# The setup of a gated delta-rule kernel: log1p in another form, and four things in another order

**Profiler page.** One profiled execution on the slowest core, in us unless ns is written; L12 is line 12 of the kernel. 1 busy time (PEld: TensorE's weight loads), 2 busy tenths in 40 slices (PEclk: granted clock), 3 DMA queues, 4 the chain that ended last, 5 costly groups with the idle time before them and its releaser, 6 DMA issues.

```text
span 2711.2 us, 71108 instructions
## 1 busy us (share of the span) xinstructions
PE 2630.7 (97%) x23972; PEld 2304.5 (85%) x23972; DVE 2242.5 (83%) x4904; ACT 2246.5 (83%) x7476; POOL 2018.6 (74%) x1823
## 2 busy tenths in 40 slices
PE   5799999999999999999999999999999999998998
PEld 4688888888888888888888888888888888886886
DVE  6788888888888888888888888888888888886453
ACT  4688888888888888888888888888888888887675
POOL 3487787777877777778778777787777877776664
PEclk8999999999999999999999999999999999998999
DMA  6222222222222222223222222222222222320010
GB/s 214 91 96 93 83 103 73 103 95 81 95 85 91 97 80 96 102 72 105 82 93 95 73 102 93 83 96 85 89 104 71 104 85 83 128 75 32 18 46 32
DMA packets 77957, 238.82 MB, mean 88 GB/s; under 512 B 8480, under 2 KB 23712, under 8 KB 61472
## 3 DMA queue, kind: packets, MB, share of 16 engines
q1 hardware_dynamic: 77600, 234.26, 24.4%
HBM read 221.12 MB, written 13.11 MB: 86 GB/s over the span
## 4 chain that ended last, share of the span: by engine, by line
PE 90%; DVE 3%; ACT 3%; issue 2%; POOL 1%; DMA 0%; SPq 0%; DVEq 0%; ACTq 0%; POOLq 0%
PE pj L1337 26%; PE pj L1492 9%; PE tr L1344 9%; PE g L1384 8%; PE st L1446 5%; PE op L1466 4%; PE op L1467 4%; PE st L1476 4%; PE st L1453 3%; PE g L1519 3%; PE bk L1405 2%; PE bk L1416 2%; PE bk L1419 2%; PE pj L1519 1%; PE bk L1436 1%
## 5 line engine op out<-in xcount | busy, mean ns | idle before, releaser
L1002 DVE SCALAR_TENSOR_TENSOR conv<-pj,cw,conv 128x511 f32<-128x511 f32 (+2 forms) x1152 | 846.9, 744 | 50.0 <-ACT conv L688 35.9
L1337 PE MATMUL pj<-xt,w_hi 128*128 128x512 f32 x2048 | 684.6, 416 | 0.0
L494 POOL TENSOR_TENSOR kq<-kq,cum 128x512 f32<-128x512 f32 x256 | 441.8, 1745 | 0.0
L1337 PE MATMUL pj<-xt,w_lo 128*128 128x512 f32 x1024 | 404.5, 395 | 0.0
L523 POOL TENSOR_TENSOR inv<-inv,x 128x512 f32<-128x512 f32 x128 | 148.6, 1161 | 334.3 <-ACT inv L747 334.3
L1337 PEld LDWEIGHTS pj<-xt,w_hi 128*128 128x128 f32 x2048 | 348.6, 190 | 46.1
L688 ACT ACTIVATE conv<-pj,cw 128x512 f32<-128x512 f32 x384 | 266.1, 693 | 119.1 <-PE pj L1337 109.1
L1079 DVE TENSOR_TENSOR y<-bk,mask 128x256 f16<-128x256 f32 x512 | 216.3, 422 | 170.0 <-PE bk L1405 163.7
L530 POOL TENSOR_TENSOR attn<-attn,part 128x512 f32<-128x512 f32 x256 | 327.4, 1279 | 0.0
L707 ACT ACTIVATE squares_out<-tr 128x128 bf16<-128x128 f32 x1024 | 273.6, 299 | 45.9 <-PE tr L1344 45.9
L1492 PE MATMUL pj<-wo,yt 128*128 128x256 f32 x1024 | 284.9, 401 | 1.5 <-DVE yt L1132 1.1
(11 more groups left out here) (265 smaller groups left out, 7884.3 us busy)
## 6 DMA issues: line engine op xcount, KB each, us to landing
xt<-xt_scratch SPq DMA_DIRECT2D x126, 1024.0 KB, 4.8
decay<-decay_scratch SPq DMA_DIRECT2D x128, 256.0 KB, 5.3
cum<-cumdecay_scratch SPq DMA_DIRECT2D x128, 256.0 KB, 5.5
w_raw<-in_w_heads SPq DMA_DIRECT2D x16, 512.0 KB, 6.9
xt_scratch<-xt SPq DMA_DIRECT2D x8, 512.0 KB, 3.8
x_in<-in_x SPq DMA_DIRECT2D x8, 512.0 KB, 4.1
out<-kq SPq DMA_DIRECT2D x16, 256.0 KB, 2.3
kq<-in_x SPq DMA_DIRECT2D x6, 512.0 KB, 5.5
```

Of the source, the lines that this page charges most:

```text
L494: last = nc.gpsimd.tensor_tensor(part, part, of(cum, p)[:, :], ALU.mult)
L1002: nc.vector.scalar_tensor_tensor(out=conv[:, i, j:SEQ], in0=pj[:, i % 2, 0:SEQ - j], scalar=cw[:, i, p // NSEQ, TAPS - 1 - j:TAPS - j], in ...
L1337: last = nc.tensor.matmul(pj[:, i % 2, :], w[:, kt, cols], x_[:, kt, :], start=(n == 0), stop=(n == 3 * KT - 1))
```

**Starting point.**

| what | value |
|---|---|
| median of 3 runs | 2712.16 us (2711.93 to 2714.58) |
| the profiled execution's own time | 2713.0 us |
| its span | 2711.2 us |
| PE, DVE, ACT, POOL busy | 97%, 83%, 83%, 74% of the span |
| granted TensorE clock, mean | 0.991 |
| granted clock at 20 to 30, 30 to 40, 40 to 50 us | 1.00, 0.76, 0.90 |
| mean DMA share in the same three stretches | 0.97, 0.89, 0.79 |
| transposes of the third sequence | 21.39 to 22.43 us |
| last gate logits end, first step of the gates starts | 49.5 us |
| TensorE idle between the K projection and the first Q transposes | 52.3 to 72.5 us |

**Task.**

```python
beta = sigmoid(x @ Wb)                       # per token and head
dt   = softplus(x @ Wa + dt_bias)
g    = dt * -exp(A_log)
# scan over tokens: M = M * exp(g); M += k (x) (v - k M) * beta; o = q M
```

**Modification.** log1p was 2 artanh(e / (2 + e)), a reciprocal and a series in the square; it becomes a polynomial of degree 9 in e. The reciprocal of beta's denominator moves from the end of the gates to behind the last K tap of the first pair. The issues of seven constant loads (tap weights, norm weight, masks, four copies of the identity; 0.67 MB) move from behind the export of the second sequence to behind that of the fifth. TensorE transposes the eighth sequence behind the logits of the seventh instead of ahead of them.

```diff
+LOG1P = (0.9999999960142667, -0.4999991418623003, 0.3333027580097012, -0.24957348520927403,
+         0.1969246205719124, -0.1535329897539316, 0.10684573502615037, -0.05775950728544647,
+         0.020277965701800738, -0.003338774638639126)
...
                 export_xt(i)
-                if i == 1:
+                if i == 4:
                     for dst, src in ((cw[:, :, :, :], conv_w), (nw[:, :], norm_w), (mask[:, :], masks)):
                         sp.dma_start(dst, src).then_inc(consts_in, DMA)
...
-                then(nc.vector.tensor_scalar(ta, tb, 2.0, None, ALU.add))
-                then(nc.vector.reciprocal(ta, ta))
-                then(nc.vector.tensor_tensor(tb, tb, ta, ALU.mult))
-                then(nc.vector.tensor_tensor(ta, tb, tb, ALU.mult))
-                then(nc.vector.tensor_scalar(td, ta, 1.0 / 17, None, ALU.mult))
-                for n in (15, 13, 11, 9, 7, 5, 3):
-                    then(nc.vector.scalar_tensor_tensor(out=td, in0=td, scalar=1.0 / n, in1=ta, op0=ALU.add, op1=ALU.mult))
-                then(nc.vector.scalar_tensor_tensor(out=td, in0=td, scalar=1.0, in1=tb, op0=ALU.add, op1=ALU.mult))
-                nc.vector.scalar_tensor_tensor(out=td, in0=td, scalar=2.0, in1=al, op0=ALU.mult, op1=ALU.add).then_inc(soft_ready, 1)
+                then(nc.vector.tensor_scalar(td, tb, LOG1P[-1], None, ALU.mult))
+                for coefficient in LOG1P[-2::-1]:
+                    then(nc.vector.scalar_tensor_tensor(out=td, in0=td, scalar=coefficient, in1=tb, op0=ALU.add, op1=ALU.mult))
+                nc.vector.tensor_tensor(td, td, al, ALU.add).then_inc(soft_ready, 1)
...
                 nc.vector.tensor_tensor_scan(td, tb, tc, 0.0, ALU.mult, ALU.add).then_inc(decay_ready, 1)
+
+            def beta_reciprocal():
                 nc.vector.reciprocal(bl, bl).then_inc(beta_math, 1)
...
                 convolve(K, 3, a)
+                if a == 0:
+                    beta_reciprocal()
...
-                if i + 1 < NSEQ:
+                if i + 2 < NSEQ:
                     turn_x(i + 1)
                 gate_logits(i)
+                if i + 2 == NSEQ:
+                    turn_x(i + 1)
```

**Predicted.** After the first 84 us TensorE is busy nearly throughout and the pair loop keeps its own pace, so an earlier start carries through whole. The gains 4.6 + 2.9 + 4.5 = 12.0 us give 2700 us, range 2696 to 2705.5.

**Outcome.** Run time stayed within half a per cent, down by 0.46%.

The kernel takes 2700.74 us (median of 6 runs, 2696.54 to 2702.06) against 2712.22 us before (6 runs, 2711.8 to 2714.58). The ratio is 0.9954 with an interval of 0.9944 to 0.9964, so 11.5 us by the medians. The profiled execution has a span of 2696.6 us, 14.6 us less than the one of before.

What follows compares the result with a forecast made beforehand.

Steps and rivals of the forecast that it cites:

- forecast sum of 12.0 us: Setup: 4.6 us from log1p, 2.9 from beta's reciprocal and 4.5 from the constants.
- one term: Ahead of the first pair's taps: moving beta's reciprocal behind the K taps was to gain 2.9 us.
- another: Where x comes in: later constant loads, with the reordered last logits and no clock drop, were to gain 4.5 us.
- nothing else would stick out: Beta's reciprocal, 3.33 us, behind the K taps: fills 2.93 us of idle time and sticks out by about 0.4 us.
- Its buffer was free at 22.43: Load of the seventh sequence: buffer free at 22.43 us, so the load can go 2.7 us earlier.
- With the last logits covering the wait for the eighth sequence: End of the logits: the new order covers that wait; part of the 4.5 us estimate, no size of its own.
- Without the drop of TensorE's clock: Stretch where x comes in: the drop to 0.76 goes away; part of the 4.5 us, no size of its own.
- If the transfers, not the issues, hold the seventh sequence: Constant loads: if their bytes delay that sequence, their gain is about 1 us and the time 2703.5 us; no chance given.
- the third term: The gain from issuing the constants later: 4.5 us, called the least certain.
- The slower way: Constants behind five exports delay ScalarE's identity copies, holding decays back 15 us; ends at 2715 us; slower: 0.02.

**Why the prediction was right, and where its steps missed.**

The prediction was 2700 us, with 2696 to 2705.5; the measured time is 2700.74. The cause of the gain is that three waits in the setup became shorter and the loop behind them, 2396 us in both kernels, was only moved forward. In the profiled executions the first scan of decays in the loop starts 11.9 us earlier (79.56 to 67.62 us): 4.9 from the later place of the constants, 4.6 from log1p, 2.4 from the reciprocal. That the forecast sum of 12.0 us came so near is partly luck: one term was 0.5 us too large and another 0.4 too small.

- **log1p (predicted 4.6 us, right).** Each step waits for the one before, and a fused step costs 0.72 us, as before. The stretch up to the second exponential fell from 12.30 to 7.73 us, 4.6 us less. With the old form put back alone, the taps started 4.59 us later, and the scan of decays 4.00, as beta's copy then waited 0.29 us for TensorE and not 0.89.
- **Beta's reciprocal (predicted 2.9 us, measured 2.4).** It filled the idle time ahead of the V taps as forecast and stuck out by 0.3 us there. The step that was mis-sized is that nothing else would stick out: beta's copy then waited 0.89 us for TensorE, 0.28 before, whose transposes of beta stand behind the Gram products in its order. The reciprocal had long ended by then (64.58 us, the transposes start at 66.26). The size of this wait is no fixed price of the move. TensorE needed 6.44 us from its first transposes of this stretch to those of beta, at a granted clock of 0.50 until 64 us. In the kernel with the old order of the last logits, where the clock rose earlier, it needed 5.69 us, the copy did not wait, and the stretch from the first gate step to the scan was 22.27 us, not 23.01. With the reciprocal put back alone, that stretch grew from 23.01 to 25.52 us.
- **The constants (predicted 4.5 us, measured 4.9; the size was near, the way there was not).** That the constants held up the seventh sequence is right: with them put back alone the first gate step came 4.60 us later, and the kernel took 2706.51 us. But two steps under the 4.5 us failed, and a third was not needed for the loss:
  - "Its buffer was free at 22.43, so it can go 2.7 us earlier." That was a misreading: the transposes at 21.39 to 22.43 us are of the fourth sequence, the third's had ended near 18.8. The load went out 5.1 us earlier, and its statistics started 3.8 us earlier.
  - "With the last logits covering the wait for the eighth sequence." With the old order put back alone the first gate step came at 44.18 us, with the new one at 44.61: no gain. After the change the eighth sequence is ready in time anyway. With the constants early, where it is not, ScalarE scales the eighth ahead of taking the seventh's high part, so TensorE waited 1.40 us for exactly what the order was to cover.
  - "Without the drop of TensorE's clock." The drop did go (1.00 from 20 to 50 us), and it had cost TensorE time: from the seventh sequence's transposes to the end of the next eight logit matmuls it took 5.15 us before (36.84 to 41.99, granted clock about 0.50) and 2.72 after (33.62 to 36.34). But with the constants put back the clock stayed at 1.00 and the gates came at 49.21 us all the same: most of what was lost there is TensorE's standing still, 3.6 us more than in the kernel after. No run has the constants early, the old order and the full clock, so what the clock alone was worth stays open.
- **"If the transfers, not the issues, hold the seventh sequence, the third term is about 1 us."** Both hold it. Seven small loads in the constants' place, 57 KB instead of 0.67 MB, held the queue for 5.05 us and moved the seventh sequence's statistics from 27.40 to 29.34 us; with the real constants it is 30.96. (By the prediction's own terms the time of this case is 2703.7 us, not 2703.5.)
- **The slower way, constants that land too late for ScalarE's copies, did not happen.** ScalarE did its copies from 47.13 to 50.7 us, right behind its exponentials, and then waited 3.76 us for VectorE.

Of the 14.6 us between the two profiled spans, 2.8 lie in the MLP, whose code is unchanged. The granted clock there, from 8 to 32 us behind the issue of the third weights, was 0.82 before and 0.95 after; with the reciprocal put back it was 0.79, and the tail was again a long one (236.57 us). The medians, 11.5 us apart, agree with the 11.9 us of the setup. The clock also differs between executions of one kernel: over 18 runs of the kernel before, its mean lay between 0.990 and 0.994 and the time between 2707.96 and 2714.43 us. The page "TensorE: Matmul & The Clock Gate" of the Trainium skill says in Part 1 that the number of matmuls at the lower clock at a kernel's start varies from run to run of one kernel. The traces agree, for code that is the same in all of them: among the first sequence's logit matmuls none took 0.63 us before, three did after, and four with the constants put back, where later ones take 0.39 us.

**What to carry to other kernels.**

Before a setup that is fed by one in-order queue, look at what each issue holds up, not only at its bytes: here the issues, with 57 KB behind them, brought more than half of the delay that 0.67 MB did (1.94 of 3.56 us). A reordering on one engine can be void where the engine that feeds it keeps another order, so follow the chain one engine back. Where a kernel's steady part keeps its pace, price a setup change by the same two or three marks in each trace, and not by the whole time alone, whose spread can be as large as one of the terms.

**What the runs showed that was not expected.**

An issue's time on the queue is not fixed by its bytes: the norm weight's issue, 0.5 KB, took 1.33 us at 21 us in the kernel before and 0.79 us at 32.5 us in the one after; seven issues of 8 KB took 0.72 us each, and the load of a sequence, 512 KB, took 0.43 us behind them. What sets it is not shown. And the setup stands on a knife's edge: with the same code up to there, the first gate step came at 44.61, 44.62 and 47.41 us in three kernels, since in the third, with beta's reciprocal put back, the eighth sequence's statistics started 1.25 us later, TensorE waited 2.03 us for it, and its clock fell to 0.50 from 40 to 42 us.
